# Top-k picks over several copies of the scores, and the router moved, in a vision tower with experts

**Profile.** One profiled execution on the slowest core, in us unless ns is written; L12 is line 12 of the kernel. 1 busy time (PEld: TensorE's weight loads), 2 busy tenths in 40 slices (PEclk: granted clock), 3 DMA queues, 4 the chain that ended last, 5 costly groups with the idle time before them and its releaser, 6 DMA issues. The chain is left out here.

```text
span 629.5 us, 11927 instructions
## 1 busy us (share of the span) xinstructions
PE 564.8 (90%) x4467; PEld 519.9 (83%) x4467; DVE 330.6 (53%) x770; ACT 244.2 (39%) x495; POOL 212.4 (34%) x211
## 2 busy tenths in 40 slices
PE   5989899988799889988998796999869999999992
PEld 5989899787799789878988695455569999999991
DVE  3154240736305620466836785699726566566561
ACT  4461504046546663566456543312112322322310
POOL 0222313022750143004410343122273556555252
PEclk9999999999799967997799778569869999999997
DMA  8625121373132002300220003700018778777631
GB/s 317 202 73 184 51 101 51 142 207 68 51 76 54 2 3 55 70 1 0 56 56 15 0 0 102 195 8 20 14 51 219 196 210 221 207 212 215 187 94 15
DMA packets 28943, 63.00 MB, mean 100 GB/s; under 512 B 4452, under 2 KB 18468, under 8 KB 28900
## 3 DMA queue, kind: packets, MB, share of 16 engines
q1 hardware_dynamic: 24296, 58.91, 32.6%
q0 software_dynamic: 4608, 3.55, 3.4%
HBM read 51.82 MB, written 10.62 MB: 99 GB/s over the span
## 5 line engine op out<-in xcount | busy, mean ns | idle before, releaser
L1195 PE MATMUL bank<-xgm,wgm 128*128 128x144 f32 x384 | 82.2, 297 | 0.5 <-ACT xgm L1279 0.5
L1196 PE MATMUL bank<-xgr,wgr 128*128 128x144 f32 x384 | 79.8, 290 | 0.0
L1346 POOL DMA_INDIRECT out<-ys,idx x32 | 51.0, 1594 | 69.0 <-DMA out<-ys,idx 54.8
L750 PE MATMUL bank<-pt,vp 72*128 72x72 f32 x256 | 56.5, 319 | 12.9 <-ACT os L866 12.9
L905 POOL TENSOR_TENSOR pr<-pr,ri 72x288 f32<-72x288 f32 x32 | 21.2, 662 | 137.2 <-DVE ri L972 136.9
L1284 ACT ACTIVATE sl<-bank 128x288 f32<-128x288 f32 x48 | 19.7, 410 | 110.2 <-PE bank L1196 110.2
L1195 PEld LDWEIGHTS bank<-xgm,wgm 128*128 128x128 f32 x384 | 60.9, 194 | 1.0 <-ACT xgm L1279 0.7
L1196 PEld LDWEIGHTS bank<-xgr,wgr 128*128 128x128 f32 x384 | 61.4, 194 | 0.0
L750 PEld LDWEIGHTS bank<-pt,vp 72*128 72x128 f32 x256 | 47.8, 233 | 14.6 <-ACT os L866 9.9
L407 PE MATMUL bank<-xh,w1h 128*128 128x288 f32 x144 | 44.1, 307 | 7.2 <-DVE w1l L530 7.2
L1212 PE MATMUL bank<-wdh,ah 128*72 128x192 f32 x192 | 49.8, 259 | 0.7 <-DVE al L1403 0.7
(11 more groups left out here) (194 smaller groups left out, 1602.5 us busy)
## 6 DMA issues: line engine op xcount, KB each, us to landing
wgm<-in_Wgu SPq DMA_DIRECT2D x16, 768.0 KB, 5.3
wd<-in_Wd SPq DMA_DIRECT2D x16, 576.0 KB, 8.1
v_scratch<-vtok SPq DMA_DIRECT2D x9, 768.0 KB, 3.5
vp<-v_scratch SPq DMA_DIRECT2D x8, 864.0 KB
wgr<-in_Wgu SPq DMA_DIRECT2D x16, 384.0 KB, 6.8
xraw<-in_xT SPq DMA_DIRECT2D x3, 864.0 KB, 5.9
vtok<-in_W SPq DMA_DIRECT2D x6, 384.0 KB, 6.6
x3Tm<-in_Wqp SPq DMA_DIRECT2D x6, 384.0 KB, 3.4
```

What stands on the lines that cost most here:

```text
L750: pe.matmul(B[6][:, cs], vp[c][:, at:at + DM], pt[:, b % 2, cs], start=True, stop=True)
L1195: pe.matmul(o, wgm[u][:, f:f + 128], xgm[u][:, :], start=True, stop=False)
L1196: ins = pe.matmul(o, wgr[u][:, f:f + 128], xgr[u][:, :], start=False, stop=True)
L1346: pool.indirect_dma_start(out_rows, bass.IndirectOffsetOnAxis(ap=idx[:, h, e:e + 1], axis=0), ys[e % 2][:, h, :], None, compute_op=ALU.add ...
```

**Timings so far.**

- median of 3 runs: 634.66 us (631.87 to 636.04)
- profiled execution, and its span: 631.28 us, 629.5 us
- busy: PE, DVE, ACT, POOL: 564.8, 330.6, 244.2, 212.4 us
- second block starts: 387.2 us
- first of B's picks, last one ends: 405.6, 450.3 us
- last shared product on PE ends: 442.9 us
- first expert product on PE: 462.6 us
- GpSimd subtraction, 128x288 (L911): 762 ns mean

**Task.**

```python
scores = sigmoid(x @ gate_weight.T)                        # 1152 x 16
topk_score, topk_ids = lax.top_k(scores.T, 144)            # for each expert its 144 best tokens
xg = x[topk_ids]
out = (silu(xg @ Wg.T) * (xg @ Wu.T)) @ Wd.T               # per expert
y = zeros.at[topk_ids].add(out * topk_score)
shared = (silu(x @ Ws_g.T) * (x @ Ws_u.T)) @ Ws_d.T        # every token
h = h + y + shared
```

**Modification.** Picks go over copies of the scores that stand 32 partitions apart (two copies for A, four for B): each round strikes its eight maxima out of one copy into the next, so that one search for places, over all partitions, serves two or four rounds. The steps are 44 for A (42 of them now inside the attention block, 4 of these in the last ring) and 40 for B. The results are laid flat by ScalarE (values) and VectorE (places) before the merge. The other groups' transposes move from the end of the ring to its 14th place and their logits and sigmoid to the 16th; there the main evacuation goes to VectorE and the rest to ScalarE, and `OWNER` gives VectorE another place. In the second block the last group's transposes and router come ahead of the shared experts, whose gate and up products are made in five passes of a split into high and low parts (fp32r) rather than in fp32; ScalarE and GpSimd make the parts. The split of the projection's weights moves into the first ring.

```diff
-            if n % 3 == 0:
-                ins = dve.max(self.tops[:, rs8], self.scores)
-            elif n % 3 == 1:
-                ins = dve.max_index(self.topi[:, rs8], self.tops[:, rs8], self.scores)
-            else:
-                ins = dve.match_replace(self.scores, self.tops[:, rs8], self.scores, -1.0)
+            if self.phase == 0:
+                ins = dve.max(best, self.states[r])
+            elif self.phase == 1 and closes:
+                ins = dve.max_index(self.topi[:, cs], self.tops[:, cs], self.span)
+            else:
+                ins = dve.match_replace(self.states[(r + 1) % turns], best, self.states[r], -1.0)
...
-OWNER = "AAAAAAAADADADADADADADADA" + "AD"
+OWNER = "AAAAAAAADADADADADADDADADAD"
+TURN_AT, LOGITS_AT, SIGMOID_AT = 14, 16, 17
-PICKS_2 = [0, 0, 3, 3, 3, 3, 3, 6]
-PICKS_3 = [3, 3, 2, 2, 2, 2, 6, 6]
+PICKS_2 = [0, 0, 2, 2, 2, 2, 2, 4]
+PICKS_3 = [2, 2, 2, 2, 2, 2, 6, 6]
+PICKS_RING = 4
+TURNS_A, TURNS_B = 2, 4
...
# scalar, attention block, group(g)
+                        if k == 9 and first:
+                            high_parts(act, NQC, proj_parts, 0)
+                        if k == SIGMOID_AT and not first:
+                            act.wait_ge(s_rps, g)
+                            act.activation(sel[:, ds((g - 1) * G, G)], B[1][0:E, 0:G], ACT.Sigmoid).then_inc(s_sc, 1)
...
# tensor, second block
-                        pe.matmul(o, wsm[:, fs], xm, start=True, stop=False)
-                        ins = pe.matmul(o, wsr[:, fs], xr, start=False, stop=True)
+                        ins = in_parts(pe, o, (x3h[u][:, :], x3l[u][:, :], x3s[u][:, :]),
+                                       (wsh[:, fs], wsl[:, fs], wshh[:, fs], wsrl[:, fs]), True, True, w_stationary=True)
...
-                pe.wait_ge(s_ws, 2 * 16)
-                gate_up_sh(0, 0)
                 pe.wait_ge(s_xtok, NG * NT)
                 for t in range(NT):
                     pe.transpose(B[6][:, t * T:(t + 1) * T], xtok[:, t, 0:DM], ident[0:T, 0:T])
...
                 logits(pe, B[6][:, 0:G], slice(N - G, N)).then_inc(s_rps, 1)
+                pe.wait_ge(s_wslo, 2)
+                gate_up_sh(0, 0)
+                gate_up_sh(0, 1)
...
# scalar, second block
                 output_sh(NG - 1)
+                act.wait_ge(s_top, ROUNDS // TURNS_B * (2 * TURNS_B + 1))
+                for r in range(TURNS_B):
+                    flatten(flatB, topsB, TURNS_B, r, 0, ROUNDS // TURNS_B).then_inc(s_flat, 1)
...
# gpsimd, second block: the weights' parts ahead of the products
+                x3_low(0)
+                pool.wait_ge(s_ws, 16)
+                pool.tensor_copy(wsh[:, :], wsm[:, :]).then_inc(s_wshi, 1)
...
+                pool.tensor_tensor(wsl[:, :], wsm[:, :], wsh[:, :].bitcast(F32), ALU.subtract).then_inc(s_wslo, 1)
+                pool.tensor_tensor(wsrl[:, :], wsr[:, :], wshh[:, :].bitcast(F32), ALU.subtract).then_inc(s_wslo, 1)
```

More of the change, by code:

```diff
@@ L88, with __init__, rows, picks @@
 class Pick:
-    def __init__(self, dve, scores, tops, topi, s_top):
-        self.dve, self.scores, self.tops, self.topi, self.s_top, self.n = dve, scores, tops, topi, s_top, 0
-    def steps(self, count):
-        dve = self.dve
-        for n in range(self.n, self.n + count):
-            rs8 = slice(8 * (n // 3), 8 * (n // 3) + 8)
-            if n % 3 == 0:
-                ins = dve.max(self.tops[:, rs8], self.scores)
-            elif n % 3 == 1:
-                ins = dve.max_index(self.topi[:, rs8], self.tops[:, rs8], self.scores)
-            else:
-                ins = dve.match_replace(self.scores, self.tops[:, rs8], self.scores, -1.0)
+    def __init__(self, dve, states, span, tops, topi, s_top):
+        self.dve, self.states, self.span, self.tops, self.topi = dve, states, span, tops, topi
+        self.s_top, self.n, self.round, self.phase = s_top, 0, 0, 0
+    def rows(self, r):
+        return slice(32 * r, 32 * r + E)
+    def steps(self, count):
+        dve, turns = self.dve, len(self.states)
+        for _ in range(count):
+            r, c = self.round % turns, self.round // turns
+            cs = slice(8 * c, 8 * c + 8)
+            closes = r == turns - 1 or self.round == ROUNDS - 1
+            best = self.tops[self.rows(r), cs]
+            if self.phase == 0:
+                ins = dve.max(best, self.states[r])
+            elif self.phase == 1 and closes:
+                ins = dve.max_index(self.topi[:, cs], self.tops[:, cs], self.span)
+            else:
+                ins = dve.match_replace(self.states[(r + 1) % turns], best, self.states[r], -1.0)
+            self.phase += 1
+            if self.phase == (3 if closes else 2):
+                self.round, self.phase = self.round + 1, 0
+            self.n += 1
             ins.then_inc(self.s_top, 1)
-            dve.wait_ge(self.s_top, n + 1)
-        self.n += count
+            dve.wait_ge(self.s_top, self.n)
+def picks(turns):
+    return 2 * ROUNDS + -(-ROUNDS // turns) - 1
 def layer_norm(dve, link, src, ln, turn, s_var, s_std, s_xtok, spare):
@@ L197, in vit_moe_kernel @@
         sel = x3Tr128[DR:DR + E]
-        scA = sel[:, 0:NA]
-        topsA, topiA = sel[:, N - 2 * CAP:N - CAP], sel[:, N - CAP:N].bitcast(U32)
+        selA = x3Tr128[DR:DR + 32 + E]
+        statesA = [selA[32 * r:32 * r + E, 0:NA] for r in range(TURNS_A)]
+        pickA = selA[:, N - G:]
+        topsA = pickA[:, 0:8 * ROUNDS // TURNS_A]
+        topiA = pickA[:, CAP:CAP + 8 * ROUNDS // TURNS_A].bitcast(U32)
         s_watt = sem("s_watt")
@@ L288, in vit_moe_kernel @@
             s_id = sem("s_id")
+            s_zero = sem("s_zero0")
             s_x0 = sem("s_x0")
@@ L368, in _ @@
                 pool.memset(pspare[:, :], 0.0)
+                pool.memset(x3Tr128[DR:128, WC:], 0.0).then_inc(s_zero, 1)
+                pool.wait_ge(s_zero, 1)
                 pool.memset(gm[:, :], 0.0)
@@ L663, in bank, with place @@
                 return B[RING_BANKS[i % 4]]
+            def place(g, k):
+                return k if k < TURN_AT or (isinstance(g, int) and g == 0) else k + 2
             @block.sync
@@ L766, in group @@
                     first = isinstance(g, int)
-                    for i in range(NQK):
+                    for k in range(NQK):
+                        if k == TURN_AT and not first:
+                            x3_turn(g - 1, TURN_AT)
+                        i = place(g, k)
                         ring_free(g, i)
-                        cs, ts = slice(i * 128, (i + 1) * 128), ds(g * G, G)
+                        cs, ts = slice(k * 128, (k + 1) * 128), ds(g * G, G)
                         in_parts(pe, bank(i)[:, 0:G], (x2h[:, ts], x2l[:, ts], x2s[:, ts]),
                                  (wh[:, cs], wl[:, cs], whh[:, cs], wrl[:, cs]), True, True, w_stationary=True).then_inc(s_qk, 1)
-                    if not first:
-                        x3_turn(g - 1, NQK)
+                        if k == LOGITS_AT and not first:
+                            pe.wait_ge(s_qkd, evacuated("D", g, TURN_AT + 1))
+                            pe.wait_ge(s_qka, evacuated("A", g, TURN_AT + 2))
+                            pe.wait_ge(s_hsum, g)
+                            logits(pe, B[1][:, 0:G], ds((g - 1) * G, G)).then_inc(s_rps, 1)
                     last = NQK if first else RING
@@ L781, in group @@
                     for b in range(NB):
-                        if b == 1 and not first:
-                            pe.wait_ge(s_hsum, g)
                         if b + AHEAD < NB:
                             scores(g, b + AHEAD)
-                        if b == 1 and not first:
-                            logits(pe, B[1][:, 0:G], ds((g - 1) * G, G)).then_inc(s_rps, 1)
                         if b == NB - 2:
@@ L820, in by_pair, with ring_item @@
                 return o.rearrange("q (n t) -> q n t", t=9)
-            def ring_item(eng, g, i, evac):
+            def ring_item(eng, g, k, evac):
+                i = place(g, k)
                 eng.wait_ge(s_qk, items(g) + i + 1)
-                p, w = (i % 12) // 3, i % 3
+                p, w = (k % 12) // 3, k % 3
                 wait(eng, s_e, g * NB)
                 def column(o, rows, j):
-                    if i < NQK // 2:
+                    if k < NQK // 2:
                         return o[rows, :, j, :]
                     return o[rows, :, j].rearrange("q (n t) -> q n t", t=9)
-                m, r = (qm, qr) if i < NQK // 2 else (km, kr)
+                m, r = (qm, qr) if k < NQK // 2 else (km, kr)
                 if w > 0:
-                    return evac(column(m, slice(0, DM), 2 * p + w - 1), by_pair(bank(i)[:, 0:G]), bqks[:, i:i + 1])
-                evac(column(r, slice(0, DR), 2 * p), by_pair(bank(i)[0:DR, 0:G]), bqks[0:DR, i:i + 1])
-                return evac(column(r, slice(0, DR), 2 * p + 1), by_pair(bank(i)[DR:128, 0:G]), bqks[DR:128, i:i + 1])
```

(221 more changed lines are left out.)

10 lines of the change are left out of this document (5 added, 5 removed).

**Forecast.** It took VectorE's picks of B to end last before the change, TensorE's shared experts after. Experts 11 us earlier, perhaps 2 from less idle, 4 in attention, 2 given back: stated sum 15 to 17 us, giving 618 us, range 608 to 628.

**Outcome.** Change in run time: -5.3%.

The changed kernel takes 600.96 us (598.77 to 602.65, four runs) against 634.84 us (631.87 to 636.04, four runs): the ratio is 0.9471, interval 0.9426 to 0.9516. That is 34 us; the forecast was 17, with 608 as its lower end. The profiled execution, the fastest of the four, has a span of 597.0 us (629.5 before).

The account below looks back on a forecast made before the run.

Parts of the forecast that it names:

- an estimated 4 us: Attention block: a table load saved per group and transposes leaving the ring's end give 4 us in all.
- 11 us, perhaps 13: Second block: experts start near 451 us, 11 us earlier; a shorter TensorE idle ahead of them may add 2 us.
- the price of the sigmoid's move: Attention, ScalarE: sigmoid next to the square root saves one table load of 1.28 us per group.
- Some 8 us earlier: Second block, VectorE: B's picks can start near 397.5 us instead of 405.6, 8 us earlier.
- 40 steps at 0.83 us: Second block, VectorE: B's 40 steps at the old price per step end near 431 us, some 19 us earlier.
- give perhaps 2 us back: Attention's last ring: the four picks moved there cost perhaps 2 us.
- The forecast's starting point: Second block before the change: VectorE's picks of B end last, running from 405.6 to 450.3 us.
- other 12 us: Second block before the change: merge, gather and turning take 12 us besides B's picks.
- the end of the shared experts: Second block, TensorE: after the change the shared experts end last instead of the picks, near 440 us.
- the clock again low for the first half: Second block, TensorE: shared experts run their first half at low clock, ten split passes costing 2.7 us, not 1.35.
- The price of a split pass: Shared experts, TensorE: ten passes for 288 columns cost 1.35 us at the high clock, 2.7 at the low.
- The way named for not being faster: First group's ring stalls ScalarE on projection weights; shared block stays at low clock, ending near 454: about 634 us together.

**Why the forecast of 17 us was half of what came.**

The changed kernel takes 601.0 us where the kernel before takes 634.8, a ratio of 0.9471 (0.9426 to 0.9516). The forecast was 618 us, in a range of 608 to 628. Its direction was right. It gave the attention block an estimated 4 us less 2 for the picks that move into its last ring, and the block behind it 11 us, perhaps 13. Between the two profiled executions attention lost 11.9 us and the second block 21.5. Most of the gain, then, is in the second block: TensorE's shared experts and VectorE's picks of the second half (B) both end 44.2 us into it, where they ended at 67.5 and 63.1. The rest is in attention, where the place of the sigmoid alone is worth 10 us. Both terms of the sum were too small, in large part through TensorE's clock. (By its own terms the sum is 13 to 15 us; the stated 15 to 17 leaves out the 2 us given back.)

**In attention the step that failed is the price of the sigmoid's move, one table load of 1.28 us per group on ScalarE.** One load per group is saved, as forecast. But what the sigmoid cost was where its loads stood: two of them in the second batch of attention, ahead of outputs that TensorE waits for. In groups 1 and 2 TensorE stood still for 2.2 us and then ran some 17 us at half clock, in a part that keeps it busy. Two runs pin it to the sigmoid. With the sigmoid alone put back into the second batch the changed kernel took 611.1 us, so 10 us came back. With the sigmoids alone made plain copies in the kernel before, it took 622.4 us, and its attention block ended 10.0 us earlier. In that run the softmax part of group 1 took 37.4 us where it took 46.3 with the sigmoid: TensorE was idle for 1.6 us less and, for almost the same products, busy for 7.3 us less (mean clock 1.00, not 0.82). So the wait is the smaller part and the clock the larger. Group 3 is another case: its fall stands behind a wait of 2.56 us that ended as the sigmoid's first load began, and it came with plain copies too.

No run shows a gain from the rest of the router's move: with transposes and logits in it the ring grew from 18.5 to 20.6 us, and the last ring, with four picks on VectorE as well, from 18.7 to 22.7.

**The picks went as forecast, but they had not been what ended last.** "Some 8 us earlier" for the start was 7.6 us. For 40 steps at 0.83 us, 33 us, the trace has 33.4. Four picks in the last ring "give perhaps 2 us back": TensorE waited 2.80 us behind that ring. The forecast's starting point, that VectorE's picks end last in the second block of the kernel before, does not hold. The shared experts ended 4.4 us behind the picks there (454.7 against 450.3 us), and TensorE could turn the places only 3.3 us after VectorE had them ready. This wait lay hidden in the "other 12 us" for merge, gather and turning.

**In the second block the step that failed is the end of the shared experts.** The forecast had them end some 53 us into the block, 9 us behind the picks, with "the clock again low for the first half". They ended at 44.2 us, together with the picks. The price of a split pass was right: one starts every 0.13 us at full clock and 0.24 at half (0.135 and 0.27 forecast). GpSimd had the weights split 2 us sooner than thought (0.82 us for each copy, 1.81 for each subtraction, not 2 for all). The rest is mostly the clock: it was low for 10 us, over within the first pair of items, while with the fp32 products of the kernel before it was low for 31 us. From the end of both to the first expert product it took 9.7 us (about 11 forecast); before, 7.9 us behind the shared experts, for there ScalarE had no values to lay flat. So the end that counts moved 23.3 us ahead, and 1.8 us were lost behind it: 21.5 us and not 11 to 13.

Both halves of the second block's change are needed. With the shared experts back in fp32 and all else kept, the kernel took 621.2 us, and the block was 78.3 us long, no shorter than before (75.4), although the picks were done 18.9 us earlier in it. With B's picks over one copy and the split kept, it took 610.3 us, and TensorE waited 12.8 us for the picks.

**The way named for not being faster did not come about.** It had the first group's ring stall on the projection's weights and the clock low throughout the shared block; the first group was 1.0 us longer, and the clock rose early.

**What to carry to other kernels.**

Look for the granted clock before pricing a wait of TensorE: a small instruction on another engine may cost the wait once and half the clock after it. Place a function that needs its own table next to a switch that has to be made anyway, and where no output is waited for behind it. Where two engines run beside one another to a common merge, find the last piece of work of each before calling one the last to end, shorten both, and check by lengthening each alone.

**What the runs showed of the hardware.**

A TensorE without a gap did not by itself get its full clock back. In three traces with fp32 shared products the second block's low stretch lasted 31 us, more than 20 of them with no gap on TensorE; in three with the split products, behind the same transposes and logits, it lasted 10 to 14 us. Which property of the products does this was not isolated.

In the kernel before, the clock fell in groups 1 and 2 with a wait of 2.2 us, for 17 us each time; no wait of 1 us stands in these groups of the changed kernel, and the clock stayed full there. Yet with the same code it fell in two other runs without such a wait: in group 2 alone with the shared experts in fp32 (for 10 us), and in both groups with B's picks over one copy (mean 0.87 and 0.88). And behind the waits of 2.19 us with the sigmoid put back it fell for 3 and 14 us. So the wait is not the only thing that counts, and what else does is open. The gain in the attention block itself varies: with the same code there, the second block started at 375.3, 376.4 and 380.2 us in three traces, and at 385.0 with the sigmoid put back.

The table loads take 1.28 us each here; the Trainium skill gives a load about this figure and adds a drain to every switch, in "ScalarE: Activation LUTs", section "What ACT_TABLE_LOAD costs". In these traces the next activation starts within 0.02 us of the load's end (in the kernel before, a load from 221.16 to 222.44 us, then an activation at 222.46), so no drain is seen there.
